# A quantised gated feed-forward on one core: a deeper lag for the gated side, and another place for the odd tiles' addition

## The diff under test

The transposes of zh, their eviction, the down product and the taking of the even results run one step later than before (n = i - 2 and i - 3 in place of i - 1 and i - 2), zh has three buffers in place of two, and the loop has one step more. VectorE's addition of the odd tiles (still for n = i - 3) moves from ahead of the x maximum to between the multiplication by the gate and the maximum of its result. No operation is added or resized.

```diff
@@ -375,7 +375,7 @@
         zrd = sb("zrd", [P, 4], F32, p4)
         zxn = sb("zxn", [P, 4, D], F32, p4)
         zxT = sb("zxT", [P, 2, KD, P], BF16, p4)
-        zg, zh = sb("zg", [P, 2, 512], F32, p4), sb("zh", [P, 2, FF], F32, p4)
+        zg, zh = sb("zg", [P, 2, 512], F32, p4), sb("zh", [P, 3, FF], F32, p4)
         zd = sb("zd", [P, 2, D], F32, p4)
         zhT = sb("zhT", [P, 2, KF, P], BF16, p4)
         QMAX = 127.0
@@ -389,7 +389,7 @@
         turn_bank = (bank[5], bank[5], bank[5], bank[6], bank[3], bank[5])
 
         def loop4(step, first):
-            for i in range(first, NT + 3):
+            for i in range(first, NT + 4):
                 step(i)
 
         def tile(n):
@@ -656,7 +656,7 @@
                         pool.wait_ge((z_zd, z_resd)[n % 2], nth(n // 2 - 1))
                         pool.sem_inc(pool_goes, 1)
                         pool.tensor_scalar(zrd[:, n % 4:n % 4 + 1], of_h(zdq2, n), dmean[:, 0:1], 1.0, ALU.mult, ALU.mult).then_inc(z_rd, 1)
-                    n = i - 3
+                    n = i - 4
                     if tile(n) and n % 2 == 0:
                         pool.wait_ge(z_zd, nth(n // 2 + 1))
                         pool.sem_inc(pool_goes, 1)
@@ -845,7 +845,7 @@
                         act.wait_ge(z_deq, nth(n + 1))
                         act.wait_ge(z_g, nth(n + 1))
                         act.activation(zg[:, :, :], g_banks, ACT.Silu, scale=zdeq[:, n % 3, 0:1]).then_inc(z_silu, 1)
-                    n = i - 1
+                    n = i - 2
                     if tile(n):
                         act.wait_ge(z_hT, nth(n + 1))
                         act.wait_ge(z_d, nth(n - 1))
@@ -853,8 +853,8 @@
                     n = i
                     if tile(n):
                         act.wait_ge(z_sc, nth(n + 4))
-                        act.activation(zh[:, n % 2, :], zh[:, n % 2, :], ACT.Identity, scale=of_h(zsc2, n), bias=rnd[:, 0:1]).then_inc(z_hq, 1)
-                    n = i - 2
+                        act.activation(zh[:, n % 3, :], zh[:, n % 3, :], ACT.Identity, scale=of_h(zsc2, n), bias=rnd[:, 0:1]).then_inc(z_hq, 1)
+                    n = i - 3
                     if tile(n) and n % 2 == 0:
                         act.wait_ge(z_rd, nth(n + 1))
                         act.wait_ge(z_d, nth(n + 1))
@@ -1113,25 +1113,27 @@
                         dve.bn_stats(zst6[:, :], x_all[:, n, :])
                         dve.drain()
                         dve.bn_aggr(zmv[:, n % 2, :], zst6[:, :]).then_inc(z_stats, 1)
+                    n = i + 4
+                    if tile(n):
+                        dve.wait_ge(z_xn, nth(n + 1))
+                        dve.tensor_reduce(zmax2[:, 0:1], zxn[:, n % 4, :], AXX, ALU.max, apply_absolute_value=True).then_inc(z_max, 1)
+                    n = i + 1
+                    if tile(n):
+                        dve.wait_ge(z_hT, nth(n - 2))
+                        dve.wait_ge(z_u, nth(n + 1))
+                        dve.wait_ge(z_silu, nth(n + 1))
+                        dve.scalar_tensor_tensor(out=zh[:, n % 3, :].rearrange("p (h m) -> p h m", h=2), in0=u_banks,
+                                                 scalar=zdeq[:, n % 3, 1:2], in1=zg[:, :, :], op0=ALU.mult, op1=ALU.mult).then_inc(z_h2, 1)
                     n = i - 3
                     if tile(n) and n % 2 == 1:
                         dve.wait_ge(z_rd, nth(n + 1))
                         dve.wait_ge(z_d, nth(n + 1))
                         dve.scalar_tensor_tensor(out=x_all[:, n, :], in0=d_bank[:, 0:D], scalar=zrd[:, n % 4:n % 4 + 1],
                                                  in1=x_all[:, n, :], op0=ALU.mult, op1=ALU.add).then_inc(z_resd, 1)
-                    n = i + 4
-                    if tile(n):
-                        dve.wait_ge(z_xn, nth(n + 1))
-                        dve.tensor_reduce(zmax2[:, 0:1], zxn[:, n % 4, :], AXX, ALU.max, apply_absolute_value=True).then_inc(z_max, 1)
                     n = i + 1
                     if tile(n):
-                        dve.wait_ge(z_hT, nth(n - 1))
-                        dve.wait_ge(z_u, nth(n + 1))
-                        dve.wait_ge(z_silu, nth(n + 1))
-                        dve.scalar_tensor_tensor(out=zh[:, n % 2, :].rearrange("p (h m) -> p h m", h=2), in0=u_banks,
-                                                 scalar=zdeq[:, n % 3, 1:2], in1=zg[:, :, :], op0=ALU.mult, op1=ALU.mult).then_inc(z_h2, 1)
                         dve.wait_ge(z_h2, nth(n + 1))
-                        dve.tensor_reduce(zmax2[:, 1:2], zh[:, n % 2, :], AXX, ALU.max, apply_absolute_value=True).then_inc(z_h, 1)
+                        dve.tensor_reduce(zmax2[:, 1:2], zh[:, n % 3, :], AXX, ALU.max, apply_absolute_value=True).then_inc(z_h, 1)
                     x, h = tile(i + 4), tile(i + 1)
                     if x or h:
                         cols = slice(0 if x else 1, 2 if h else 1)
@@ -1552,14 +1554,14 @@
                         for j in range(KD):
                             m = pe.transpose(xq_bank[:, j * P:(j + 1) * P], zxn[:, n % 4, j * P:(j + 1) * P], ident[:, :])
                         m.then_inc(z_xT, 1)
-                    n = i - 1
+                    n = i - 2
                     if tile(n):
                         pe.wait_ge(z_hq, nth(n + 1))
                         pe.wait_ge(z_hTs, nth(n))
                         if n == 0:
                             pe.wait_ge(a_res, nth(TB * NB))
                         for j in range(KF):
-                            m = pe.transpose(hT_banks[:, j // 4, (j % 4) * P:(j % 4 + 1) * P], zh[:, n % 2, j * P:(j + 1) * P], ident[:, :])
+                            m = pe.transpose(hT_banks[:, j // 4, (j % 4) * P:(j % 4 + 1) * P], zh[:, n % 3, j * P:(j + 1) * P], ident[:, :])
                         m.then_inc(z_hT, 1)
                     n = i + 1
                     if tile(n):
```

## The computation

```python
def _act_quant(x):
    scale = 127.0 / jnp.clip(jnp.max(jnp.abs(x), axis=-1, keepdims=True), 1e-05)
    return jnp.clip(jnp.round(x * scale), -128.0, 127.0) / scale
...
gate = jax.nn.silu(_bitlinear(x, w_gate))      # 256 -> 1024
up = _bitlinear(x, w_up)                       # 256 -> 1024
return _bitlinear(gate * up, w_down)           # 1024 -> 256
...
x = x + jnp.tanh(g_ffn[1]) * _L1_ffn_ref(_layernorm(x, axis=-1), ...)
```

## Where the time went without the edit

| what | value |
|---|---|
| median of 3 runs | 895.77 us (893.17 to 895.91) |
| profiled execution: time, span | 893.78 us, 892.0 us |
| TensorE matmuls busy over the span | 842.3 us (94%) |
| VectorE busy | 606.7 us (68%) |
| ScalarE busy | 639.5 us (72%) |
| GpSimd busy | 474.9 us (53%) |
| of 780 to 800 us: TensorE, VectorE, ScalarE, GpSimd | 17.77, 17.49, 16.48, 14.88 us of 20.00 |

### Profiler output for the unedited kernel

How to read it: one execution, slowest core, us unless ns; L and a number is a source line. 1 busy time by engine, 2 the same in 40 slices (tenths; PEclk the granted TensorE clock), 3 DMA queues, 4 the chain that set the end, 5 groups by cost and what they waited for, 6 DMA issues and landing times. The chain is left out here.

```text
span 892.0 us, 22719 instructions
## 1 busy us (share of the span) xinstructions
PE 842.3 (94%) x6802; PEld 709.1 (79%) x6818; DVE 606.7 (68%) x2172; ACT 639.5 (72%) x1785; POOL 474.9 (53%) x973
## 2 busy tenths in 40 slices
PE   4899999999999999999999999989899998898887
PEld 3799888888998888899898886657798895566665
DVE  2566666666666666666666866676777776988885
ACT  3677777887777777887778778755444446888886
POOL 1655455355535545553555633385355555777771
PEclk9999999999999999999999999999999999999999
DMA  8410110111011011101003200000222210011011
GB/s 205 132 45 6 48 47 0 47 47 47 0 47 47 7 40 47 47 0 47 24 12 107 96 1 1 1 1 1 72 72 71 71 48 1 15 35 36 25 37 48
DMA packets 31410, 37.45 MB, mean 42 GB/s; under 512 B 6016, under 2 KB 22528, under 8 KB 31360
## 3 DMA queue, kind: packets, MB, share of 16 engines
q1 hardware_dynamic: 31072, 36.85, 12.8%
q10 hardware_dynamic: 288, 0.00, 0.0%
HBM read 24.26 MB, written 12.58 MB: 41 GB/s over the span
## 5 line engine op out<-in xcount | busy, mean ns | idle before, releaser
L545 POOL TENSOR_SCALAR probs<-probs,rowinv 128x128 f32<-128x128 f32 x256 | 96.2, 376 | 159.3 <-DVE rowinv L930 157.8
L704 ACT ACTIVATE probs<-probs,negmax 128x256 f32<-128x256 f32 x256 | 127.6, 498 | 0.0
L546 POOL TENSOR_SCALAR probs<-probs,rowinv 128x256 f32<-128x256 f32 x256 | 122.7, 479 | 0.0
L1280 PE MATMUL banks<-ident,probs 128*128 128x128 f32 x768 | 106.7, 274 | 0.8 <-POOL probs L546 0.7
L924 DVE CUSTOM_DVE_ANT_0 probs<-banks,mask 128x256 f32<-128x256 f32 x256 | 107.4, 419 | 0.0
L1267 PE MATMUL banks<-k_sb,q_sb 64*128 64x256 f32 (+1 forms) x1024 | 103.2, 342 | 2.7 <-ACT q_sb L695 1.9
L930 DVE RECIPROCAL rowinv<-rowsum 128x4 f32<-128x4 f32 x128 | 22.4, 175 | 119.0 <-ACT probs L704 118.9
L702 ACT ACTIVATE probs<-probs,negmax 128x128 f32<-128x128 f32 x256 | 100.6, 393 | 2.2 <-DVE negmax L924 2.1
L1267 PEld LDWEIGHTS banks<-k_sb,q_sb 64*128 64x128 f32 x1024 | 87.0, 190 | 17.6 <-issue 11.6
L1294 PE MATMUL banks<-probsT,v_sb 128*64 128x256 f32 (+1 forms) x1024 | 97.3, 332 | 0.0
L922 DVE CUSTOM_DVE_ANT_0 probs<-banks,mask 128x128 f32<-128x128 f32 x256 | 73.3, 286 | 28.4 <-PE banks L1267 28.2
(11 more groups left out here) (237 smaller groups left out, 2360.0 us busy)
## 6 DMA issues: line engine op xcount, KB each, us to landing
x_all<-in_x_dram SPq DMA_DIRECT2D x16, 256.0 KB, 2.9
ctx_sb<-in_ctx_dram SPq DMA_DIRECT2D x16, 256.0 KB, 3.1
ctx_turned_high<-cTH SPq DMA_DIRECT2D x16, 256.0 KB, 2.4
ctx_turned_low<-cTL SPq DMA_DIRECT2D x16, 256.0 KB, 2.6
acH<-ctx_turned_high SPq DMA_DIRECT2D x16, 256.0 KB, 2.7
acL<-ctx_turned_low SPq DMA_DIRECT2D x16, 256.0 KB, 2.9
out_dram<-x_all SPq DMA_DIRECT2D x16, 256.0 KB, 2.1
raw<-in_L_xattn_W_q_dram SPq DMA_DIRECT2D x1, 1024.0 KB, 7.8
```

Of the source, the lines that this page charges most:

```text
L545: pool.tensor_scalar(probs[:, r, 0:P], probs[:, r, 0:P], rowinv[:, r, 0:1], 1.0, ALU.mult, ALU.mult)
L546: pool.tensor_scalar(probs[:, r, P:BLK], probs[:, r, P:BLK], rowinv[:, r, 1:2], 1.0, ALU.mult, ALU.mult).then_inc(norm_done, 1)
L704: act.activation(probs[:, r, P:BLK], probs[:, r, P:BLK], ACT.Exp, bias=negmax[:, r, 1:2], scale=-1.0, accum_out=rowsum[:, r, 1:2]).then_in ...
L1280: i = pe.transpose(pT_bank[h][:, n * P:(n + 1) * P], probs[:, r, c:c + P], ident[:, :])
```

## On the chip

The edit hardly moved the run time (+0.31%).

The changed kernel takes 898.22 us (median of 9 runs, 897.71 to 899.24) against 895.91 us before (9 runs): ratio 1.0031, 95% interval 1.0019 to 1.0043. It is slower by 2.3 us.

A forecast was written before the change was run, and what follows sets the result against it. The prediction took VectorE's back-to-back operations to bound the last stage: 0.12 us saved per pair over 14 to 16 pairs, about 1.8 us, tail zero, so 895.77 - 1.8 = 894.0 us, 8 times in 10 between 889.5 and 897.0.

The forecast's parts named there:

- VectorE sets the pace of the last stage: Last stage: VectorE issues its operations back to back, 8.47 us per pair of tiles, and none waits for TensorE.
- The gain in VectorE's own order: Addition between multiplication and maximum fills a 0.04 us pause, adds 0.08 us overlap: 0.12 us per pair, about 1.8 us.
- The added step of the tail: End of last stage: one step more, but last tiles' multiplication, maximum and quantisation no longer wait for transposes; counted zero.
- The strongest way to slower: Added step in series at the end, transposes, eviction and down product, 3.0 us without the gain: 898.8 us; slower 0.13.
- TensorE's wait for the odd result was slack: TensorE's down product waits 0.88 us per pair for VectorE's odd-tile addition; removing this wait itself saves no time.
- adds no work to VectorE: Last stage: the change gives VectorE no additional work, so what it can win lies in VectorE's own order.

## Looking back

### Why the prediction was wrong

The prediction was 894.0 us, a gain of 1.8 us, with 889.5 to 897.0 as range; measured were 898.22 us against 895.91. The main cause of the outcome: the change moves GpSimd's addition of the even results by one step, onto VectorE's scale operation (a clip and a multiplication on 128x2), which then lasts 0.62 us in place of 0.17 in the steady pairs of tiles, 4.4 us in the whole stage. With that addition put one step further, and everything else of the change kept, the kernel took 892.57 us; with the scale operation issued as two one-column instructions and the addition left where it collides, 893.75 us.

- **VectorE sets the pace of the last stage: right.** From 760 to 865 us of either trace, before and after, the timeline lists no wait of VectorE but its own pause of 0.30 us ahead of the scale operation, save one of 0.67 us in each, and each stretch of its 0.17 us operation moves the next multiplication. A pair of tiles went from 8.47 to 8.79 us. In the last five tiles it is not so: there VectorE before the change did wait for TensorE's products, 0.33, 1.03 and 0.41 us ahead of three multiplications, where the prediction said that it never does.
- **The gain in VectorE's own order, estimated at 0.12 us per pair: right.** It was read from a 0.04 us pause behind the multiplication and a 0.08 us overlap between neighbours that don't depend on each other; in the trace after, the addition overlaps the multiplication by 0.09 us and the maximum overlaps the addition by 0.08. Without the collision (the addition put one step further) the pair takes 8.31 us, 0.16 less than before, and over tiles 6 to 26 (ten pairs) 83.84 us in place of 85.28, 0.14 per pair. The 892.57 us of that kernel, 0.9973 (0.9963 to 0.9983) of the 895.09 before, show what the rest of the change is worth: 2.5 us, where 1.8 was forecast.
- **The added step of the tail, counted as zero: about right.** From the multiplication of tile 26 to the end the stage takes 31.2 us after and 31.6 us before: 1.6 us less up to the last multiplication, where of VectorE's waits for TensorE only one of 0.55 us is left, and 1.2 us more behind it. The strongest way to slower that was named, 3.0 us for a round of transposes, eviction and down product in series, gives nearly the measured time (898.8 us), but by luck: the end as a whole did not get longer.
- **TensorE's wait for the odd result was slack: right for the kernel before.** The change removed the 0.88 us per pair; the pair without the collision is 0.14 to 0.16 us shorter, close to the 0.12 of VectorE's own order, so the 0.88 did not lie on the path. The new order without the deeper lag turned the same wait into 2.19 us, VectorE stood still for 3.07 us, and that kernel took 920.41 us: the slack did not cover the delay that the order gives to the emptying of the bank, nor TensorE's lower clock behind the wait.
- **The step that failed: that the change "adds no work to VectorE", so that only VectorE's own order had to be summed.** No instruction was added, but the sum took durations from before as fixed and left out what else would run beside them. GpSimd's addition of the even results went from n = i - 3 to n = i - 4; the diff shows it, and the prediction does not speak of it. As it is done for even tiles only, one step is a change of parity: it moved from the steps without an odd result into those with one. Before, VectorE reached its scale operation 3.81 us after the reciprocal of the step before (808.38 to 812.19) and the addition came at 3.92 (812.30), 0.11 us too late to disturb. With the odd result in the step VectorE arrives 4.08 us after that reciprocal (807.38 to 811.46) and finds the addition running since 811.34. Per pair that is 0.45 us lost and some 0.13 won, 0.32 net, which is 8.79 - 8.47. In the kernel before, this move of the addition alone, without lag and order, stretched the scale operation to 0.44 us and cost 0.24% (0.13 to 0.35).

That the scale operation is held by what GpSimd is doing, and does not wait for data, is seen in three places: all ten that lasted 0.46 to 0.63 us end 0.02 to 0.03 us after the addition (812.08 and 812.06 in the pair shown), the reciprocal of the same shape keeps 0.17 us under the same addition, and the one-column form of the same arithmetic keeps 0.15 us under it.

The Trainium skill, page "SBUF — State Buffer", section "Who interferes with whom", says that VectorE and GpSimd share one pair of SBUF ports, that a tensor_scalar in a mode that uses both ports takes the pair, and that whoever issues first holds it for the whole instruction while the other blocks. The traces agree with that rule: the scale operation is held where the addition began 0.12 us ahead of it, and free where the scale operation began 0.11 us first. That the port pair is the thing held was not measured by itself.

### What to carry to other kernels

When a lag of a software pipeline is changed, look at every operation that moves with it, on the engines that aren't the bottleneck too, and ask what of the pacing engine will then run beside it. Where an operation is done in every second step, one step of lag changes what it meets. A short operation whose duration differs between its instances, and whose end follows an operation of another engine, is likely held up by it; to test it, move the other operation or change the form of the short one. Here either removed the loss.

### What the runs showed of the hardware that was not expected

A VectorE tensor_scalar on two float32 per partition, 0.17 us alone, lasted up to 0.63 us in the changed kernel, and 0.75 us once in the kernel before with the addition one step later, held by a GpSimd tensor_tensor on 128x256 of 0.73 us; as two tensor_scalars on one element it took 0.22 us under the same addition, and a reciprocal on the two elements 0.17 us. So for these small statistics the form of the instruction decided, and under the addition two instructions were faster than one. The profile counts the time held as busy time of the short instruction and not as idle time ahead of it, which stayed at 0.30 us; only the spread of its duration (0.15 to 0.63 us) shows it.
